# Pair-wise slots with a ring of four PSUM banks, grouped reciprocal roots, and a later gate product

**Profile.** The page is one execution under the profiler, slowest core; times in us unless marked ns, Lnnn a source line. Parts: engine busy times, 40 slices in busy tenths (PEclk is TensorE's granted clock), DMA queues, the critical chain, the costliest instruction groups (busy, mean ns, idle before and its releaser), DMA issues.

```text
span 288.2 us, 6685 instructions; the slowest of 8 cores (284.0 to 288.2 us)
## 1 busy us (share of the span) xinstructions
PE 245.9 (85%) x2675; PEld 195.9 (68%) x2675; DVE 174.2 (60%) x456; ACT 145.7 (51%) x304; POOL 100.9 (35%) x158
## 2 busy tenths in 40 slices
PE   0296879898999999999987599949999799996993
PEld 0175646676777787688956377837766698895892
DVE  3577746776456883467285629692556314689754
ACT  2373859576698767667146374615452402252300
POOL 2290044794229774248369002030202201321012
PEclk9997779999999999999999779986999999998999
DMA  5794001000000000000000000000000000001001
GB/s 121 223 289 140 0 3 36 2 3 0 2 3 2 0 3 2 2 0 2 2 1 2 0 2 2 1 0 2 2 0 3 2 2 0 2 0 36 1 2 36
DMA packets 5550, 6.76 MB, mean 23 GB/s; under 512 B 1200, under 2 KB 3632, under 8 KB 5520
## 3 DMA queue, kind: packets, MB, share of 16 engines
q1 hardware_dynamic: 5168, 6.06, 7.6%
q10 hardware_dynamic: 352, 0.28, 0.3%
HBM read 5.82 MB, written 0.52 MB: 22 GB/s over the span
## 4 chain that ended last, share of the span: by engine, by line
PE 48%; DVE 25%; issue 8%; ACT 7%; POOL 7%; DMA 3%; SPq 1%; POOLq 0%; DVEq 0%; ACTq 0%
PE ps_y L967 9%; PE ps_scores L939 9%; PE ps_work L907 5%; POOL rms L569 3%; PE ps_work L909 3%; PE ps_work L908 3%; PE ps_work L916 3%; DMA wcol<-in_k_rms_w 3%; ACT probs L683 3%; PE ps_work L975 2%; PE ps_work L1046 2%; PE ps_scores L943 2%; DVE qk L1399 2%; PE ps_work L1112 1%; DVE q_lo L1369 1%
## 5 line engine op out<-in xcount | busy, mean ns | idle before, releaser
L558 POOL TENSOR_SCALAR_AFFINE_SELECT probs<-probs 128x384 f32<-128x384 f32 x64 | 30.2, 503 | 74.4 <-ACT probs L683 74.4
L683 ACT ACTIVATE probs<-ps_scores 128x384 f32<-128x384 f32 (+1 forms) x96 | 44.1, 538 | 23.7 <-PE ps_scores L943 23.6
L967 PE MATMUL ps_y<-v,probs 128*64 128x66 f32 x1280 | 44.4, 224 | 2.7 <-DVE y_pair L1363 1.9
L967 PEld LDWEIGHTS ps_y<-v,probs 128*64 128x64 f32 x1280 | 40.0, 137 | 7.6 <-issue 6.0
L569 POOL TENSOR_TENSOR rms<-msq,neg_half 128x8 f32<-128x8 f32 x24 | 40.2, 1674 | 2.0
L1369 DVE SCALAR_TENSOR_TENSOR q_lo<-ps_work,wqk,q_hi 128x512 fp32r<-128x512 f32 x16 | 12.0, 748 | 40.0 <-ACT q_hi L691 40.0
L939 PE MATMUL ps_scores<-q_lo,k_hi 64*128 64x256 f32 (+2 forms) x128 | 30.4, 470 | 0.0
L743 ACT ACTIVATE sq<-ps_work 128x512 f32<-128x512 f32 x32 | 19.2, 600 | 21.8 <-PE ps_work L909 19.4
L1399 DVE TENSOR_TENSOR qk<-qk,rms 128x512 f32<-128x512 f32 x32 | 23.6, 757 | 10.3 <-POOL rms L569 9.8
L907 PE MATMUL ps_work<-w_lo,xT_hi 128*128 128x512 f32 x48 | 24.1, 502 | 5.6 <-DVE xT_lo L1578 4.4
L939 PE MATMUL ps_scores<-q_hi,k_hi 64*128 64x256 f32 (+2 forms) x128 | 22.0, 339 | 0.0
(11 more groups left out here) (219 smaller groups left out, 495.4 us busy)
## 6 DMA issues: line engine op xcount, KB each, us to landing
hT<-in_gate_up_T SPq DMA_DIRECT2D x3, 256.0 KB, 7.2
dn<-in_down_T SPq DMA_DIRECT2D x1, 576.0 KB, 9.3
xin<-in_x SPq DMA_DIRECT2D x2, 256.0 KB, 2.9
hT<-in_Wk SPq DMA_DIRECT2D x2, 256.0 KB, 6.5
hT<-in_Wq SPq DMA_DIRECT2D x2, 256.0 KB, 8.1
probs<-in_WkT SPq DMA_DIRECT2D x1, 512.0 KB, 7.8
hT<-in_Wv SPq DMA_DIRECT2D x2, 256.0 KB, 8.5
wp<-in_Wproj SPq DMA_DIRECT2D x1, 512.0 KB, 10.2
```

The source lines that it names most:

```text
L558: last = pool.affine_select(out=v, in_=v, compare_op=ALU.is_ge, fill=0.0, base=0, pattern=[[0, len(cols)], [1, P]], channel_multiplier=-1)
L683: act.activation(pr[2 * (m % 2) + b][:, c0:c0 + n], ps_s[(3 * m + k) % 2][b][:, skipped:skipped + n], ACT.Exp).then_inc(exp_ready, 1)
L967: last = pe.matmul(ps_y[rows_, i * P:i * P + VW], pr[h % 4][:, at:at + P // 2], vg[g][:, j, c:c + VW], start=(j == 0), stop=(j == i))
```

**Old kernel.**

- median of 3 runs: 290.3 us (290.16 to 290.37)
- the profiled execution: 289.89 us, span of its slowest core 288.2 us
- TensorE (PE) busy: 245.9 us, 85%
- VectorE (DVE) busy: 174.2 us, 60%
- ScalarE (ACT) busy: 145.7 us, 51%
- GpSimd (POOL) busy: 100.9 us, 35%
- chain that ended last: PE 48%, DVE 25%, issue 8%, ACT 7%, POOL 7%

**Task.**

```python
# x: (16, 512, 128); 16 heads of 64; q, k, v from (128, 1024) matrices
def layer(x):
    h = layernorm(x)
    q, k, v = heads(h @ Wq), heads(h @ Wk), heads(h @ Wv)
    q, k = rmsnorm(q) * wq, rmsnorm(k) * wk        # root of the mean square over 64, per head
    gate = softplus(einsum(k, unit(u)) / 8)        # one number per key and head
    bias = -max(i - j, 0) * softplus(omega) * slopes * gate
    a = softmax(causal(q @ k.T / 8 + bias))
    x = x + layernorm((a @ v) @ Wproj)
    h = layernorm(x)
    w = top 4 of 16 experts, within 2 of 4 groups, normalised * 2.5
    y = sum_e w_e * ((silu(h @ G_e.T) * (h @ U_e.T)) @ D_e.T) + shared(h)
    return x + layernorm(y)
```

**Patch.** The two slots of a pair become one: scores of units 0 and 1, both pv products of the pair before, scores of unit 2, then the other pieces. pv draws its bank from the same ring, which has four banks; the number of banks in all is the same. The powers on GpSimd for q and k chunks go away: VectorE forms the mean squares of four chunks at once, ScalarE takes logarithm and exponential, and VectorE makes one Newton step. In the prologue the gate product (gl) stands behind the last query product, and VectorE makes the query scale, which waits for four small loads, after it has made the low part of xT instead of before. The wait for the alibi rows of the keys moves from the first score product to the bias product of the unit. In the first iteration VectorE evacuates v instead of ScalarE. The result of proj is copied to SBUF by ScalarE, and the statistics and the normalisation read the copy.

```diff
-PROLOGUE = [("xT", 0)] + [("qk0", i) for i in range(7)] + [("gl", 0), ("qk0", 7)]
-PROLOGUE += [("v0", i) for i in range(4)] + [("qk1", 0), ("tk", 0), ("tq", 0), ("al", 0), ("qk1", 1)]
+PROLOGUE = [("xT", 0)] + [("qk0", i) for i in range(8)] + [("gl", 0)] + [("v0", i) for i in range(4)]
+PROLOGUE += [("qk1", 0), ("qk1", 1), ("tk", 0), ("tq", 0), ("al", 0), ("qk1", 2)]
...
-    [("tq", 1), ("tk", 1), ("qk1", 2)],
-    [("qk1", 3), ("qk1", 4)],
-    [("tq", 2), ("tk", 2), ("qk1", 5)],
...
+    [("tq", 1), ("tk", 1), ("qk1", 3), ("qk1", 4)],
+    [("tq", 2), ("tk", 2), ("qk1", 5), ("ty", 0), ("qk1", 6), ("qk1", 7)],
+    [("tq", 3), ("tk", 3), ("v1", 0), ("ty", 1), ("v1", 1), ("v1", 2), ("v1", 3), ("xT", 0)],
+    [("tq", 4), ("tk", 4), ("qk0", 0), ("ty", 2), ("al", 1), ("qk0", 1), ("qk0", 2)],
...
+    [("xnT", 0), ("tq", 4), ("tk", 4), ("route", 0), ("ty", 2), ("al", 1), ("gate", 0), ("up", 0)],
+    [("tq", 5), ("tk", 5), ("gate", 1), ("up", 1), ("ty", 3), ("gate", 2), ("up", 2)],
...
+LAST_SLOT = []
+for slots, before in ((FIRST_SLOTS, False), (SECOND_SLOTS, True), ([LAST_SLOT], True)):
+    for m, slot in enumerate(slots):
+        if m or before:
+            slot[0:0] = [("pv", (2 * m - 2) % 16), ("pv", (2 * m - 1) % 16)]
+SLOTS = {0: FIRST_SLOTS, 1: SECOND_SLOTS, 2: [LAST_SLOT]}
+
+
+RING = 4
 ALL_PIECES = [(-1, *p) for p in PROLOGUE] + [(t, *p) for t in SLOTS for slot in SLOTS[t] for p in slot]
-
-PROJ_SLOT = 2
+RING_END = len(ALL_PIECES)
...
+def done_before(t, m):
+
+    return [(int(kind[2]), int(i == 7)) for kind, i in (others(t, m - 1) if m else PROLOGUE[-4:] if t == 0 else [])
+            if kind in ("qk0", "qk1") and i in (3, 7)]
...
-            def chunk_rms(t, off, group, i):
-
-                n = group * N_QK // 2 + i
-                pool.wait_ge(ssq_ready, nth(t, off, N_QK, n))
-                pool.tensor_scalar(msq[:, i % 2, :], ssq[:, i % 2, :], 1.0 / D, EPS, ALU.mult,
-                                   ALU.add).then_inc(msq_ready, 1)
-                pool.wait_ge(msq_ready, nth(t, off, N_QK, n))
-                pool.tensor_tensor(rms[:, group, tile_of(i), is_k(i), :], msq[:, i % 2, :], neg_half[:, 0:HG],
-                                   ALU.pow).then_inc(rms_ready, 1)
...
+            def roots(t, off, g, is_q):
+
+                n = nth(t, off, 4, 2 * g + is_q)
+                act.wait_ge(msq_ready, n)
+                act.activation(ms_log[:, :, :], msq[:, :, :], ACT.Ln).then_inc(ms_log_ready, 1)
+                act.wait_ge(ms_log_ready, n)
+                act.activation(ms_inv[:, :, :], ms_log[:, :, :], ACT.Exp, scale=-0.5).then_inc(ms_inv_ready, 1)
...
+                if kind == "proj":
+                    act.wait_ge(proj_ready, 1)
+                    act.activation(normed[:, :, :].rearrange("p n c -> p (n c)"), bank(t, kind)[:, :],
+                                   ACT.Copy).then_inc(proj_copied, 1)
+                if kind in ("v0", "v1") and t != 0:
...
-                    if m % 4 == 0:
-                        pe.wait_ge(alT_ready, nth(t, 0, 2, m // 4))
-                    if (t, m) == (0, 0):
-                        pe.wait_ge(al_rows_ready, PAIRS // 2)
...
+                    if k == 0 and m % 4 == 0:
+                        pe.wait_ge(alT_ready, nth(t, 0, 2, m // 4))
+                        if (t, m) == (0, 0):
+                            pe.wait_ge(al_rows_ready, PAIRS // 2)
...
-                if h >= 1 or not first_head(t, off):
-                    pe.wait_ge(y_normed, nth(t, off, H, h - 1))
+                y = bank(t, "pv", h)
...
-                    if b == 0:
-                        scores(t, m, 0)
-                        scores(t, m, 1)
-                    else:
-                        scores(t, m, 2)
-                    for kind, i in SLOTS[t][s][:PV_AFTER[b]]:
-                        piece(t, kind, i)
-                    if m >= 1:
-                        pv(t, 0, 2 * (m - 1) + b)
-                    elif t == 1:
-                        pv(t, -1, H - 2 + b)
-                    for kind, i in SLOTS[t][s][PV_AFTER[b]:]:
+                for m in range(PAIRS):
+                    scores(t, m, 0)
+                    scores(t, m, 1)
+                    for kind, h in pvs(t, m):
+                        piece(t, kind, h)
+                    scores(t, m, 2)
+                    for kind, i in others(t, m):
...
+            def mean_squares(t, off, g, is_q):
+
+                dve.wait_ge(ssq_ready, nth(t, off, N_QK, g * N_QK // 2 + is_q * NT + NT - 1))
+                dve.tensor_scalar(msq[:, :, :], ssq[:, is_q, :, :], 1.0 / D, EPS, ALU.mult, ALU.add).then_inc(msq_ready, 1)
+
+            def root_fixed(t, off, g, is_q):
+
+                n = nth(t, off, 4, 2 * g + is_q)
+
+                def chain(ins, k):
+
+                    ins.then_inc(ms_fix_step, 1)
+                    dve.wait_ge(ms_fix_step, 2 * (n - 1) + k)
+
+                dve.wait_ge(ms_inv_ready, n)
+                chain(dve.scalar_tensor_tensor(out=ms_fix[:, :, :], in0=ms_inv[:, :, :], scalar=-0.5, in1=ms_inv[:, :, :],
+                                               op0=ALU.mult, op1=ALU.mult), 1)
+                chain(dve.tensor_tensor(ms_fix[:, :, :], ms_fix[:, :, :], msq[:, :, :], ALU.mult), 2)
+                dve.scalar_tensor_tensor(out=rms[:, g, :, 1 - is_q, :], in0=ms_fix[:, :, :], scalar=1.5, in1=ms_inv[:, :, :],
+                                         op0=ALU.add, op1=ALU.mult).then_inc(rms_ready, 1)
...
+                    for n, (kind, i) in enumerate(others(t, m)):
+                        piece(t, kind, i)
+                        if n == 1:
+                            for g, is_q in done_before(t, m):
+                                root_fixed(t, 1 - g, g, is_q)
+                                for k in range(NT):
+                                    scale_chunk(t, 1 - g, g, is_q * NT + k)
...
+                if kind in ("v0", "v1") and t == 0:
+                    g = int(kind[1])
+                    dve.wait_ge(v_proj, nth(t, off, N_V, g * NT + i))
+                    if i == 0 and not first_head(t, off):
+                        dve.wait_ge(y_ready, nth(t, off, H, HG * (g + 1) - 1 - H))
+                    dve.tensor_copy(vg[g][:, i, 0:HG * VW].rearrange("p (h d) -> p h d", d=VW)[:, :, 0:D],
+                                    bank(t, kind, i)[:, :].rearrange("p (h d) -> p h d", d=D)).then_inc(v_ready, 1)
...
+                    if (kind, i) == ("xT", 0):
+                        query_scale()
+                        unit_u()
+                        omega_slopes()
```

More of the change, by code:

```diff
@@ L74, with pvs, others @@
 LATE_WEIGH = 8
+def pvs(t, m):
+    return [p for p in SLOTS[t][m] if p[0] == "pv"]
+def done_before(t, m):
+    return [(int(kind[2]), int(i == 7)) for kind, i in (others(t, m - 1) if m else PROLOGUE[-4:] if t == 0 else [])
+            if kind in ("qk0", "qk1") and i in (3, 7)]
+def others(t, m):
+    return [p for p in SLOTS[t][m] if p[0] != "pv"]
 def offset(t, kind, i):
@@ L82, in offset @@
         return 1
-    if kind in ("qk1", "v1", "tq", "tk", "al") or kind == "ty" and i < 7:
+    if t == 0 and kind in ("ty", "pv"):
+        return 0
+    if kind in ("qk1", "v1", "tq", "tk", "al") or kind == "ty" and i < 7 or kind == "pv" and t == 1 and i < 14:
         return 0
@@ L139, in bank @@
             return ps_w[ALL_PIECES.index((t, kind, i)) % RING]
+        ps_y = ps_w[RING_END % RING]
+        EARLIER_BANK = ps_w[(RING_END + 1) % RING]
+        U_BANK = ps_s[0][0]
         w_hi = sb("w_hi", [P, 3 * HD], F32R)
@@ L181, in build @@
         sq = [sb(f"sq{k}", [P, HG * D]) for k in range(2)]
-        ssq = sb("ssq", [P, 2, HG])
-        msq = sb("msq", [P, 2, HG])
+        ssq = sb("ssq", [P, 2, NT, HG])
+        msq, ms_log, ms_inv, ms_fix = (sb(n, [P, NT, HG]) for n in ("msq", "ms_log", "ms_inv", "ms_fix"))
         rms = sb("rms", [P, 2, NT, 2, HG])
@@ L290, in build @@
         tri_ready = sem("tri_ready")
[L291 to L293 removed]
+        ms_log_ready = sem("ms_log_ready")
+        ms_inv_ready = sem("ms_inv_ready")
+        ms_fix_step = sem("ms_fix_step")
+        proj_copied = sem("proj_copied")
         first_normed = sem("first_normed")
+        wqk_ready = sem("wqk_ready")
         w1_split = sem("w1_split")
@@ L427, in build @@
             "v0": (v_ready, N_V, lambda i: i), "v1": (v_ready, N_V, lambda i: NT + i),
-            "xT": (xT_hi_ready, 1, lambda i: i), "proj": (ln_out["lna"], 1, lambda i: i),
+            "xT": (xT_hi_ready, 1, lambda i: i), "proj": (proj_copied, 1, lambda i: i),
             "xnT": (xnT_hi_ready, 1, lambda i: i), "route": (route_tanh, 1, lambda i: i),
@@ L583, in prologue @@
                     split_w1(n, k, g)
-                for i in range(2):
-                    chunk_rms(0, 0, 1, i)
             def iteration(t):
[L589 to L593, removed]
+                for m in range(PAIRS):
+                    if m == 2 and t == 1:
                         ln_rsqrt("ln2", t, -1)
```

(130 more changed lines are left out.)

104 lines of the change are left out of this document (31 added, 73 removed), and 22 rows, old and new, of tables (FIRST_SLOTS, SECOND_SLOTS).

**Forecast.** TensorE was taken as the limit between 69 and 138 us, with gains where it waits. The terms gave 3 + 1.5 + 2.5 = 7 us, less about 0.5: 290.3 - 6.5 = 283.8 us, range 277.5 to 290.5.

**Outcome.** New time over old: 0.960, so faster.

The changed kernel takes 278.85 us (median of 4, 277.07 to 281.0) against 290.34 us before, a ratio of 0.960 with a 95% interval of 0.953 to 0.967. The profiled execution took 278.59 us, and its slowest core spans 276.8 us.

What follows compares the result with a forecast made beforehand.

Steps and rivals of the forecast that it cites:

- The term for this stretch: 152 to 200 us: earlier masks, a proj bank freed by a copy, pv products without a wait between save some 2.5 us.
- The term for the powers on GpSimd: 57 to 69 us and the stretch ahead: powers become a few short operations per four chunks, gaining 1.5 us.
- The prologue term: Prologue: low part of xT about 1 us, gate product's 2.8 us wait covered, alibi rows 0.5 us; 3 us in sum.
- The loss term: Longer bursts of pieces, no stretch named: about 0.5 us taken off the summed gains.
- The way in which the kernel would have become slower: Merged slots: pieces behind six exponentials, 0.5 us wait per slot over 16 slots, later gains gone, 294 us; slower: 0.12.

**Why the direction and the range held, and most of the terms did not.**

The forecast was 283.8 us, with a range of 277.5 to 290.5; the measurement is 278.85 us against 290.34, ratio 0.960 (0.953 to 0.967). The gain is 11.5 us where 6.5 were forecast.

**The main cause** is the one slot per pair on a shared ring of four banks. With both, and with the powers put back on GpSimd, the kernel took 281.5 us, which is 9.2 of the 11.5 us. The ring alone, with two slots per pair, gave 4 us (286.8 us), and merged slots on a ring of three with one bank for pv took 319.1 us, as the second pv product of a slot then waits for the division of the first, 25.6 us in 16 waits. So on the ring the one slot per pair is worth some 5 us where the powers stay. This step contains the new prologue, which alone gave no clear gain, the copy of proj, which alone gave none, and the v copies on VectorE, which were not tried alone. Where the grouped roots stand it is worth 15.7 us: a kernel with every other part of the change but two slots per pair took 294.5 us. Most of the distance between 5 and 15.7 us is what the grouped roots with their block of scalings cost in two slots, 11 us alone (301.6 us).

**What it changes** is how engines with a fixed order meet. Before, in a pair of the second sequence, VectorE did the routing comparison from 186.34 to 190.5 us with a head's division and a gate piece behind it. TensorE waited 3.6 us for that piece's bank, and its next scores ran at half clock (0.50). With the merged slot TensorE has both pv products and a score unit to do meanwhile, and its idle time in this pair fell from 3.61 to 1.84 us. In the second sequence, up to its last pair, its idle time fell from 10.30 to 3.72 us and the granted clock rose from 0.93 to 1.00, and the stage from 102.61 to 85.07 us. The ring alone had brought it to 98.0 us, ring and merged slots with the powers kept to 89.6 us. The first sequence gained nothing from the merged slots: 80.41 us before, 79.5 with the ring alone, 82.67 with merged slots and powers, 82.48 in the whole change. The Trainium skill, in "TensorE: Matmul & The Clock Gate", section "Architectural detail: the array is 16× 32×32, not 1× 128×128", says that the queues of ScalarE and VectorE are strictly first in, first out. The trace agrees: the division whose product had ended at 187.4 us started at 190.50 us, behind the comparison.

**The term for this stretch was mis-sized.** It was given 2.5 us, for earlier masks, a freed proj bank and pv without a wait. It measured 17.5 us on core 4 up to the last pair, or 12.7 us together with the last pair's stage, to which some of the work moved. The forecast took the routing chain as a cost that stays and so its wait as one that stays; the chain stayed, and half of its pair's idle time went. It also left out most of the clock: before, the mean of 0.93 over 102.61 us means some 14 us at the half level (0.07 x 102.61 / 0.5), and in the merged order none of it at that level. That is an estimate from these rows and would be worth about 7 us, beside 6.6 us of idle time; the rest of the 17.5 us was not separated. The freed proj bank by itself gave nothing (291.6 us with the copy alone).

**The term for the powers on GpSimd failed.** Taking them away was to give 1.5 us around 57 to 69 us, in the first sequence. The reading of the path was right: before, the chain that ended last runs through these powers there. But the first sequence's pairs took 82.67 us with the powers put back into the changed kernel and 82.48 us without, so the term was worth 0.2 us on core 4, and 0.6 us by the medians of the eight cores (82.4 and 81.8 us). The pair that begins near 54 us was 1.8 us shorter without them (16.21 against 18.02 us), and the pairs behind it gave most of this back. What the grouped roots gave they gave in the second sequence, 89.63 to 85.07 us up to the last pair, where the powers had held up the root of the layer norm behind them, and where nothing had been forecast for them. Over the whole kernel it came to 2.6 us, near the noise.

The first sequence as a whole got 2.07 us longer on core 4 (from 0.4 us shorter to 4.1 us longer on the others). The time went in the third pair, from 53.80 to 70.01 us, which took 16.21 us instead of 11.14 and in which TensorE was busy for 11.13 us. VectorE first waited 1.43 us for the root of the layer norm, normalised, and only then divided the two heads, for which TensorE waited 2.0 us; then it scaled four chunks for 2.50 us ahead of the v copies, for which TensorE waited 2.6 us. How much of the 2.07 us is the merged order and how much the v copies on VectorE was not separated.

**The prologue term was too large.** 3 us were forecast, and the first scores came 1.95 us earlier, with one more chunk product ahead of them. The wait for the low part of xT fell from 4.4 to 3.2 us, the 1 us that was forecast. The gate product, forecast to be covered behind the last query product, waited 2.8 us as before: its weights were ready at 25.6 and 25.7 us in the two kernels, since VectorE reached them behind the sums of squares and the first scaling. The wait for the alibi rows stayed at 2.3 us, from 2.4. With the new prologue alone the kernel took 290.1 us, no clear gain.

**The loss term was too small.** 0.5 us was set aside for longer bursts of pieces. The last pair and the projection took 4.82 us more and the rest 1.20 us more. All eight weighing pieces now stand in the last pair's slot, where six of them had been done before that pair; TensorE waits 2.0 us for the last of them, and core 4 then ran from 216 to 220 us at a mean clock of 0.57, mostly the half level. Of the 4.82 us, 4.26 are busy time and 0.56 idle time; how the busy time divides between the moved pieces and the clock was not separated. The way in which the kernel would have become slower, bank waits of 0.5 us in each of 16 slots, came about in the first sequence by its sum, though not spread over the slots: the idle time of TensorE rose there from 3.77 to 8.45 us, and the two bank waits of one pair told above are 4.6 us. In the second sequence it fell to 3.72 us.

So the range held in part by luck: errors of both signs fell on each other, and the term that proved the largest was there with the right sign and far too small. The median lies 1.35 us above the lower bound, and one of its four runs (277.07 us) below it.

**What to carry to other kernels.**

Where engines run in a fixed order, look for the place at which a long operation of one engine stands ahead of a short one that another waits for, and give the waiting engine a block of ready work there; whether the long operation can be made shorter is a second question. What a part is worth depends on the rest: one slot per pair gave some 5 us with the powers and 15.7 us with the grouped roots. So parts are judged by taking them out of the whole as well as by putting them in alone, and two such numbers are compared only where the edits are the same. Work that is moved to the end of a pipeline comes back there, here as part of the 4.8 us of the last pair.

**What the runs showed that had not been expected.**

One execution of the changed kernel met a third level of the granted clock. Core 4 and core 0 of the changed kernel, late windows (core 4's first, then core 0's; length, TensorE busy, granted clock):

```profile
212.00:216.00 4.00, 1.92 (x7) 1.00 0.00 0
216.00:220.00 4.00, 4.00 (x24) 0.57 0.00 0
...
230.00:240.00 10.00, 10.00 (x77) 0.81 0.01 2
...
260.00:270.00 10.00, 9.91 (x70) 0.81 0.01 2
```

```profile
212.00:220.00 8.00, 6.28 (x32) 0.57 0.00 0
...
228.00:236.00 8.00, 7.60 (x65) 1.00 0.00 0
```

Both cores fall to the half level behind a gap at 212 us. Then core 0 returns to 1.00, and core 4 stands at 0.81 from 226 us to its end, where products of 256 columns follow each other in 0.133 us instead of the 0.117 us of the kernel before. It is an even level and not a mixture of 0.5 and 1.0, since every window of 2 us from there on has 0.81. None of the traces of the other ten kernels shows it for as long as 6 us on any core, not even that of the merged slots with the powers put back, so that the dense order brings it about is not shown. The Trainium skill, "TensorE: Matmul & The Clock Gate", section "Seeing it yourself", tells of a peak-current limit that takes a whole die to 13/16 of the clock, 0.81. The level agrees. That it holds for the whole die is not seen here: between 232 and 250 us cores 4 and 5 had 0.81 and cores 6 and 7 of the same die 1.00 and 0.97. What it costs was not separated; core 4's last stage took 42.9 us against 41.9 on core 0. It is not what lengthened the last pair's stage, as core 0 took 29.3 us for that stage too.

The reciprocal root as a power on GpSimd takes 1.64 to 1.67 us for 128x8 elements and 1.01 us for 128x4, so 24 of them filled 40.2 us of an engine, and yet taking them away was worth only some 2.6 us.
